# Reordering GpSimd and VectorE work in two loops of a ViT tower: the rounding steps around y and h plus bias, and h_new ahead of the squares

**Profiler page.** One profiled execution on the slowest core, in us unless ns is written; L12 is line 12 of the kernel. 1 busy time (PEld: TensorE's weight loads), 2 busy tenths in 40 slices (PEclk: granted clock), 3 DMA queues, 4 the chain that ended last, 5 costly groups with the idle time before them and its releaser, 6 DMA issues. The chain is left out here.

```text
span 2955.3 us, 80248 instructions
## 1 busy us (share of the span) xinstructions
PE 2745.8 (93%) x27630; PEld 2368.6 (80%) x27630; DVE 2342.7 (79%) x6177; ACT 1440.4 (49%) x3595; POOL 1663.0 (56%) x3503
## 2 busy tenths in 40 slices
PE   5899999999999999999997999999799999999996
PEld 4788888888888888888875888888788888888885
DVE  4888888888888887777765666666788888888885
ACT  2344434444344443444433333333277777777774
POOL 4666656566565665655643666666245555555554
PEclk7999999999999999999988999999799999999997
DMA  4121111111111111111103221211111111111110
GB/s 103 34 48 33 38 43 36 46 33 39 42 36 46 33 44 39 36 46 33 38 9 89 66 61 59 61 59 57 29 34 35 37 35 37 35 36 35 36 36 22
DMA packets 255356, 126.73 MB, mean 43 GB/s; under 512 B 140116, under 2 KB 253524, under 8 KB 255188
## 3 DMA queue, kind: packets, MB, share of 16 engines
q1 hardware_dynamic: 255284, 125.81, 16.7%
HBM read 90.26 MB, written 29.04 MB: 40 GB/s over the span
## 5 line engine op out<-in xcount | busy, mean ns | idle before, releaser
L501 PE MATMUL bank_four<-a_xf_t,a_w_gu 96*128 96x256 f32 x1568 | 374.0, 382 | 0.7 <-ACT a_xf_t L786 0.7
L501 PEld LDWEIGHTS bank_four<-a_xf_t,a_w_gu 96*128 96x128 f32 x1568 | 288.4, 191 | 45.4 <-ACT a_xf_t L786 0.9
L1454 PE MATMUL bank_four<-b_w_centred,b_gelu 128*128 128x193 f32 x1176 | 208.0, 333 | 27.7 <-DVE b_h_new L1677 15.4
L1454 PEld LDWEIGHTS bank_four<-b_w_centred,b_gelu 128*128 128x128 f32 x1176 | 194.4, 192 | 38.3 <-ACT b_gelu L1489 19.8
L559 PE MATMUL bank<-a_w_tok,a_pixels 128*128 128x192 f32 x1176 | 204.3, 331 | 12.2 <-DMA a_pixels<-pixels 9.4
L1489 ACT ACTIVATE b_gelu<-bank,b_b,b_scale 128x256 f32<-128x256 f32 x147 | 72.4, 562 | 288.7 <-PE bank L1429 288.7
L1011 DVE TENSOR_TENSOR a_scores<-bank_four,a_mask 128x384 f32<-128x384 f32 x392 | 189.5, 545 | 24.5 <-PE bank_four L513 24.4
L559 PEld LDWEIGHTS bank<-a_w_tok,a_pixels 128*128 128x128 f32 x1176 | 193.2, 193 | 17.4 <-issue 17.2
L706 ACT ACTIVATE a_up_tanh<-bank_four 128x256 f32<-128x256 f32 x196 | 75.2, 384 | 261.8 <-PE bank_four L501 261.8
L850 POOL TENSOR_TENSOR a_qk_c<-a_qk_n,a_rows_in 128x192 f32<-128x192 f32 x196 | 117.4, 628 | 62.7 <-DVE a_qk_n L1175 62.7
L513 PE MATMUL bank_four<-a_qk_t 16*128 16x128 f32 x2352 | 144.6, 298 | 5.2 <-ACT a_qk_t L793 4.4
(11 more groups left out here) (362 smaller groups left out, 8486.6 us busy)
## 6 DMA issues: line engine op xcount, KB each, us to landing
residual<-a_h_new SPq DMA_DIRECT2D x49, 192.0 KB, 2.1
b_h_in<-residual SPq DMA_DIRECT2D x49, 192.0 KB, 2.5
b_h_res<-residual SPq DMA_DIRECT2D x49, 192.0 KB, 2.5
residual<-b_h_new SPq DMA_DIRECT2D x49, 192.0 KB, 2.0
c_h_in<-residual SPq DMA_DIRECT2D x196, 48.0 KB, 2.1
c_h_res<-residual SPq DMA_DIRECT2D x196, 48.0 KB, 2.1
out<-c_h_new SPq DMA_DIRECT2D x196, 48.0 KB, 1.9
a_pixels<-pixels SPq DMA_DIRECT2D x14, 588.0 KB, 4.6
```

Of the source, the lines that this page charges most:

```text
L501: last = pe.matmul(gu_p[j % 2][:, part * N2:(part + 1) * N2], w_gu[:, k, part, j * 128:(j + 1) * 128], xf_t[:, k, :], start=(k == 0), stop ...
L1454: last = pe.matmul(down_p[:, c, :], gelu[:, p, j, c * 128:(c + 1) * 128], w2_c[:, j, :], start=(j == 0), stop=(j == HJ - 1))
```

**Old kernel.**

| what | before |
|---|---|
| time, median of 3 | 2955.26 us |
| profiled execution, its own time | 2957.08 us |
| span of the profile | 2955.3 us |
| busy: PE, DVE, ACT, POOL | 2745.8, 2342.7, 1440.4, 1663.0 us |
| one pass of the ternary FFN (from squares to squares in the timeline) | 1800.00 to 1809.81 us |
| one pass of the fused loop (from c_o to c_o) | 2500.54 to 2517.11 us |
| y of tile one in that pass | 0.55 us |
| chain that ended last, largest line | c_g L2219 on POOL, 3% of the span |

**Reference program.**

```python
def ternary_ffn(h):                       # "phase b", D = 192, H = 768
    x = layernorm(layernorm(h)) * g1 + b1_
    u = gelu(x @ ternary(W1).T * s1 + b1)
    u = layernorm(u) * g2 + b2_           # needs mean and variance of u
    return h + u @ ternary(W2).T * s2 + b2

def fused(h):                             # "phase c"
    y = layernorm(h)                      # attention over 64 images, 12 heads of 16
    q, k, v = y @ Wq.T + bq, y @ Wk.T + bk, y @ Wv.T + bv
    h = h + softmax(q / 4 @ k.T) @ v @ Wout.T + bout
    x = round(clip(layernorm(h) / a1, -8, 7))
    g = clip(gelu(x @ w1q.T * alpha_w1 * a1 + b1), -10, 10)
    hq = round(clip(g / a2, -8, 7))       # round: add a large constant, then take it off
    return h + hq @ w2q.T * alpha_w2 * a2 + b2
```

**Change tried.** In the ternary FFN, VectorE's order behind normalise was squares, h_new, statistics of the next couple, sums of the squares; it becomes statistics, h_new, squares, sums. In the fused loop, GpSimd's wait for the clipped hidden layer moves ahead of the last step of f_r; the first rounding step (g) moves ahead of h plus b2 of the first half; the second rounding step (hq), in tile two, also waits for y of tile two. No operation is added or removed.

```diff
--- before.py
+++ after.py
@@ -1660,13 +1660,8 @@
                     ts(var2[:], var2[:], 0.0, EPS_LN, ALU.max, ALU.add).then_inc(var2_ready, 1)
                 if s1 and not (isinstance(s1[0], int) and s1[0] == 1):
                     normalise(*s1)
-                if s3:
-
-                    n, p = s3
-                    square_v.begin(dve)
-                    dve.wait_ge(gelu_ready, n * HJ)
-                    reuse(dve, squared, n, 1)
-                    square_v.mark(tt(squares[:], gelu[:, p], gelu[:, p], ALU.mult))
+                if s0 and not (isinstance(s0[0], int) and s0[0] == 1):
+                    ln1_stats(*s0)
                 if s4:
                     n, p = s4
                     dve.wait_ge(r2_ready, n)
@@ -1676,8 +1671,13 @@
                     for c in range(2):
                         last = stt(h_new[:, p, c, :], down_p[:, c, 0:D], r2[:, c:c + 1], h_b2[:, c, :], ALU.mult, ALU.add)
                     last.then_inc(hn_ready, 1)
-                if s0 and not (isinstance(s0[0], int) and s0[0] == 1):
-                    ln1_stats(*s0)
+                if s3:
+
+                    n, p = s3
+                    square_v.begin(dve)
+                    dve.wait_ge(gelu_ready, n * HJ)
+                    reuse(dve, squared, n, 1)
+                    square_v.mark(tt(squares[:], gelu[:, p], gelu[:, p], ALU.mult))
                 if s3:
 
                     n, p = s3
@@ -2178,6 +2178,8 @@
             def body(*d):
                 for i in range(2):
                     s0, s1, s2, s3, s4 = tiles(d, i)
+                    if i == 0 and d[4]:
+                        q_steps.begin(pool)
                     if s0:
                         n, p = s0
                         steps_p.begin(pool)
@@ -2188,6 +2190,8 @@
 
                         n, p = d[4]
                         q_steps.wait(pool)
+                        if s0:
+                            pool.wait_ge(y_ready, s0[0])
                         ts(hq[:, p], g[:, p], 1.0, -ROUND, ALU.mult, ALU.add).then_inc(hq_ready, 1)
                     if s4:
                         n, p = s4
@@ -2203,20 +2207,22 @@
                         pool.wait_ge(f_mv_ready, n)
                         f_steps.link(pool, tt(f_r[:, p], f_mv[:, p, :, 1], eps[:], ALU.add))
                         f_steps.link(pool, tt(f_r[:, p], f_r[:, p], power[:], ALU.pow))
+                        if d[4]:
+                            pool.wait_ge(clipped, d[4][0] * 2)
+                            reuse(pool, down_done, d[4][0])
                         tt(f_r[:, p], f_r[:, p], inv_a1[:], ALU.mult).then_inc(f_r_ready, 1)
-                    if i == 0 and d[4]:
+                    elif i == 0 and d[4]:
                         pool.wait_ge(clipped, d[4][0] * 2)
                         reuse(pool, down_done, d[4][0])
+                    if i == 0 and d[4]:
+
+                        n, p = d[4]
+                        q_steps.mark(ts(g[:, p], g[:, p], means[:, 3:4], ROUND, ALU.mult, ALU.add))
                     if i == 0 and d[3]:
 
                         n, p = d[3]
                         reuse(pool, hn_ready, n)
                         tt(f_hb[:, p, 0], h_mid[:, p, 0], b2[:], ALU.add)
-                    if i == 0 and d[4]:
-
-                        n, p = d[4]
-                        q_steps.begin(pool)
-                        q_steps.mark(ts(g[:, p], g[:, p], means[:, 3:4], ROUND, ALU.mult, ALU.add))
                     if i == 1 and d[3]:
                         n, p = d[3]
                         tt(f_hb[:, p, 1], h_mid[:, p, 1], b2[:], ALU.add).then_inc(f_hb_ready, 1)
```

**Effect.** Run time went down by 1.4%.

The changed kernel takes 2913.41 us (median of 4 runs, 2912.57 to 2914.84) where the kernel before took 2952.77 us beside it: ratio 0.986, 95% interval 0.9844 to 0.9877, some 39 to 41 us. The span of its profile is 2910.8 us, before 2955.3 us, at a granted clock of 0.973 against 0.972 of full.

The account below looks back on a forecast made before the run. The prediction took TensorE to bound both loops where the change acts, stopping only in a few places. From 2955 us it took 25 us for the ternary FFN and 9 us for the fused loop: about 2921 us, range 2897 to 2944 us.

Parts of the forecast that it names:

- 25 us from the ternary FFN: Ternary FFN: TensorE's waits ahead of down, for h_new and gelu, shrink; 24 to 27 us counted as saved, 25 in the sum.
- 9 us from the fused loop: Fused loop, tile two: y and diff end sooner; a third of at most 31 us of TensorE waiting won, some 9 us.
- h_new ahead of the squares: Ternary FFN, VectorE: h_new comes about one squares (1.74 us) less the statistics earlier, more than down's mean wait of 0.6 us.
- the earlier statistics: Ternary FFN: GpSimd's chain for the next y starts sooner and normalise waits less; no separate size given.
- 27.7 us of idle time listed for TensorE ahead of down: Ternary FFN: down waits 15.4 us under h_new and 12.3 us under gelu, all put down to h_new.
- the 31 us of waiting: Fused loop: TensorE waits 21.0 us for diff and 21.9 us for y, 11.9 us being one start-up wait; at most 31 winnable.
- The charge for the late f_r: Fused loop: the last step of f_r, now behind the clip, delays r by some 0.25 us, an estimate.

**Why the prediction was right, and where its reason was not.**

The main cause: in the ternary FFN the new order on VectorE (statistics, h_new, squares) shortened both circles of dependences that every pass has to go round, so that TensorE no longer waits there. One circle runs through GpSimd: normalise, squares, h_new, statistics, GpSimd's scale and its part of y, normalise; its 9.82 us were the old pass. The other runs through TensorE: down, its sums, variance, normalise, squares, h_new, down. A pass went from 9.8 to 9.04 us, and the stretch from the first to the last down product from 475.8 to 440.2 us. With this part of the change alone the kernel took 2924.02 us, ratio 0.9896.

- **The time.** 2921 us were predicted, 25 us from the ternary FFN and 9 us from the fused loop; 2913.41 us were measured. In ratios the parts gave 1.04% and 0.38% of the time, about 31 and 11 us of 2953. That the first part came so near is in part luck: it was counted for h_new, which alone made the kernel slower, and the move that was only mentioned beside it was the other half of what was needed.
- **Step that failed: h_new ahead of the squares was taken to free down by itself, the earlier statistics being a help on the side.** With h_new alone moved, the kernel took 2982.81 us, ratio 1.0095. Reordering h_new inside the circle through GpSimd shortens nothing, and a stop for the scale that GpSimd makes for h_new (0.46 us) lengthened the pass to 10.39 us. The 41.4 us that normalise waited for GpSimd's part of y in the kernel before were the sign, and the forecast treated them as secondary.
- **The statistics alone were not enough either.** With them alone ahead of the squares, the kernel took 2953.25 us, ratio 0.9997. The circle through GpSimd was open (normalise waited 6.0 us for it in all), but the statistics now stood in the circle through down, ahead of h_new. In the old order that circle had the 0.80 to 0.85 us to spare that normalise waited for GpSimd; the statistics take 0.91 us, and the pass was 9.71 us, with TensorE waiting 24.1 us for h_new. So one circle bound the old pass, and each move alone leaves the pass with a circle about as long or longer; only the pair takes the squares out of both. After the change neither binds: GpSimd's part of y ends 0.9 us before normalise begins (1803.68 and 1804.58), h_new 1.2 us before down begins (1806.64 and 1807.83), and TensorE was busy for all of 300 us of this loop, where it was busy for 284.31 before.
- **Term mis-sized: 27.7 us of idle time listed for TensorE ahead of down were taken as the most that could be won.** 35.6 us were won between the down products. In one pass before:

```profile
1801.30 0.66 PE L1441 MATMUL bank<-b_ident,b_y 128*128 128x128 f32 x4
...
1802.55 4.17 PE L1454 MATMUL bank_four<-b_w_centred,b_gelu 128*128 128x193 f32 x24 [0.59 <-ACT b_gelu L1489]
```

  From the start of the transposes to the start of down it was 1.25 us there and 0.50 us after, 0.75 us less, of which the row shows 0.59 us as idle; the rest is overlap of the transposes with down, which a wait also prevents. 0.75 us times 47 or 48 passes is 35 to 36 us.
- **Fused loop: right in mechanism and size.** The forecast was that y of tile two, held by the second rounding step, would end up to 1 us sooner, and that this step would then meet the FFN's input, so that a third of the 31 us of waiting would be won. y fell from 1.53 to 0.38 us, TensorE's 21.0 us of waiting for diff became 0.4 us, and a wait of 26.2 us for the rounded FFN input came in their place. The one line that lets the second rounding step wait for y took the kernel to 2941.74 us; all of the fused change took it to 2941.02 us. With that step cut to half its columns beside the same wait, 2916.25 us were measured and TensorE's wait for the FFN input fell from 22.8 to 0.4 us: the step is what held it.
- **The charge for the late f_r was right in kind and too large.** The forecast counted some 0.25 us on r of tile two. VectorE's wait for r was 23.0 us in 47 passes with all of the fused change and 17.8 us with the one line alone, 0.11 us a pass. r has no slack there: hq waits for y and so for r, and the FFN input waits for hq. At like granted clock the kernel with all of the fused change took 4 to 5 us more than the one with the one line alone (medians of few runs: 2940.09 against 2935.55 us at 0.975 to 0.976, 2947.22 against 2942.52 us at 0.972 to 0.974), and its trace has 771.5 against 766.4 us between the fused down products. Which of the two moves, of g or of f_r, costs it was not separated by a run, and the ternary moves with the one line alone were not run.

The Trainium skill, page "SBUF — State Buffer", section "Who interferes with whom", states that a `tensor_scalar` on VectorE can enter a mode that needs the port pair shared with GpSimd, and that whoever issues first keeps the pair for the whole instruction. The traces agree: y, begun 0.06 us behind the rounding step, ended 0.12 us behind its end (2513.38 and 2513.26), and takes 0.38 us when it goes first.

**What to carry to other kernels.**

When VectorE and GpSimd pass work back and forth in a software pipeline, add up each circle of dependences and hold it against the pass; where a second circle is only a little shorter than the one that binds, a move that shortens the first can lengthen the second by as much, and an experiment with that move alone would condemn a good change. A wait of an engine that is not the bottleneck (normalise, 0.8 us a pass) can be one link of the circle that bounds it, and is also what the other circles through that operation have to spare. An operation of the kind that is blocked by a neighbour is worth putting ahead of the neighbour if a later one of its kind, which is then blocked instead, has slack: here it had almost none, and of the 31 us of waiting that could have been won some two thirds were lost again.

**What the runs showed that was not expected.**

- The blocking goes the other way too. GpSimd's steps on two numbers a row grow when VectorE squares or sums in SBUF beside them. From the timeline after:

```profile
1806.57 1.75 DVE L1680 TENSOR_TENSOR b_squares<-b_gelu 128x1536 f32<-128x1536 f32 x1
...
1807.10 1.26 POOL L1535 TENSOR_TENSOR b_r<-b_r 128x2 f32<-128x2 f32 x1
...
1808.35 0.96 DVE L1686 TENSOR_TENSOR b_squares<-b_squares 128x768 f32<-128x768 f32 x1
1808.44 0.92 POOL L1536 TENSOR_TENSOR b_r<-b_r,b_mv 128x2 f32<-128x2 f32 x1
```

  L1535 and L1536 took 0.19 us each before the change; now they end just behind the VectorE operations that they run into, and POOL's busy time rises from 1663.0 to 1727.1 us. Before, it was L1533 and L1534 that were long, 0.82 and 0.87 us in the pass from 1800.00; after, they take 0.20 and 0.69 us. Hardly anything waits for it: normalise waits 6.8 us in all for GpSimd. The same section of the Trainium skill's page "SBUF — State Buffer" states that a VectorE instruction with two SBUF inputs contends with a GpSimd instruction that reads SBUF; these rows agree.
- In the fused pass shown, one blocked VectorE operation gets through at each boundary between two GpSimd operations. c_f_y and its next step are three operations; they end at 2475.87, 2476.43 and 2477.10 us, just behind the ends of hq (2475.76), h plus bias (2476.32) and h plus b2 (2476.88).
- GpSimd's h plus b2 in the ternary FFN (L1522, 1.0 us) catches one VectorE operation in either order: before the change normalise, 1.18 us in place of 0.59, and after it the last step of the variance, 0.77 us (at 1803.90) in place of 0.17 (at 1807.75 before).
